# Graph network on one core: biases as TensorE products, one-hots from eight scalar comparisons

**Profiler page.** One profiled execution on the slowest core, in us unless ns is written; L12 is line 12 of the kernel. 1 busy time (PEld: TensorE's weight loads), 2 busy tenths in 40 slices (PEclk: granted clock), 3 DMA queues, 4 the chain that ended last, 5 costly groups with the idle time before them and its releaser, 6 DMA issues.

```text
span 4098.0 us, 57740 instructions
## 1 busy us (share of the span) xinstructions
PE 3010.3 (73%) x18158; PEld 2735.5 (67%) x18158; DVE 1296.8 (32%) x2524; ACT 776.7 (19%) x1499; POOL 3050.5 (74%) x3166
## 2 busy tenths in 40 slices
PE   0877778778787787787767777777777777777777
PEld 0766767667676676776756666666666666666666
DVE  6233333333333333333322222222222222222222
ACT  2011011101101010110122222222222222222222
POOL 5777777777777777777757777777777777777776
PEclk9966565665655556656678888888888888888887
DMA  6222222222222222222222222222222222222222
GB/s 150 56 61 60 66 61 60 63 63 61 60 63 63 61 61 65 61 61 63 64 58 65 69 67 67 67 69 67 67 66 69 67 67 66 69 67 66 67 69 56
DMA packets 257701, 271.20 MB, mean 66 GB/s; under 512 B 117080, under 2 KB 203266, under 8 KB 257604
## 3 DMA queue, kind: packets, MB, share of 16 engines
q0 software_dynamic: 100096, 205.00, 19.2%
q1 hardware_dynamic: 144348, 59.42, 6.2%
q10 hardware_dynamic: 13225, 6.40, 0.6%
HBM read 244.89 MB, written 25.66 MB: 66 GB/s over the span
## 4 chain that ended last, share of the span: by engine, by line
POOL 71%; issue 25%; SPq 1%; PE 1%; DMA 1%; POOLq 0%; DVE 0%; ACT 0%; DVEq 0%; ACTq 0%
POOL gath L461 71%; SPq L318 1%; SPq L182 0%; POOLq L470 0%; DMA node_x<-in_x 0%; PE psum L971 0%; POOLq L459 0%; PE psum L997 0%; DVE stats L651 0%; DMA gath<-h_table,idst 0%; DMA idst<-in_ids 0%; DMA hi_row<-hi_table 0%; DMA gath<-a_table,idst 0%; PE psum L1017 0%; PE psum L1024 0%
## 5 line engine op out<-in xcount | busy, mean ns | idle before, releaser
L461 POOL DMA_INDIRECT gath<-a_table,idst x1564 | 1524.9, 975 | 504.9 <-issue 476.3
L461 POOL DMA_INDIRECT gath<-h_table,idst x1564 | 1496.5, 957 | 492.7 <-issue 476.0
L971 PE MATMUL psum<-onehot,gath 128*128 128x112 f32 x6256 | 1237.4, 379 | 454.4 <-DVE gath L781 453.3
L971 PEld LDWEIGHTS psum<-onehot,gath 128*128 128x128 f32 x6256 | 1163.7, 286 | 495.2 <-DVE gath L781 494.9
L781 DVE TENSOR_TENSOR gath<-gath,psum 128x1024 f32<-128x1024 f32 x392 | 477.5, 1218 | 2685.6 <-DMA gath<-h_table,idst 1223.8
L952 PE MATMUL psum<-w_rbf_s,lhs 6*128 6x128 f32 x3128 | 594.0, 362 | 75.7 <-DMA lhs<-in_rbf 75.7
L952 PEld LDWEIGHTS psum<-w_rbf_s,lhs 6*128 6x128 f32 x3128 | 545.0, 266 | 109.2 <-DMA lhs<-in_rbf 75.7
L935 PE MATMUL psum<-ident_h,onehot 128*112 128x128 bf16 x1564 | 166.5, 268 | 465.8 <-DVE onehot L769 465.8
L935 PEld LDWEIGHTS psum<-ident_h,onehot 128*112 128x112 bf16 x1564 | 138.8, 170 | 495.6 <-issue 495.6
L955 PE MATMUL psum<-win_b,lhs 128*128 128x128 f32 x3128 | 441.4, 298 | 2.8 <-ACT lhs L602 2.8
L769 DVE TENSOR_TENSOR onehot<-rel,iota_w 128x896 f32<-128x896 f32 x392 | 427.0, 1089 | 14.4
(11 more groups left out here) (85 smaller groups left out, 1474.3 us busy)
## 6 DMA issues: line engine op xcount, KB each, us to landing
gath<-h_table,idst POOLq DMA_INDIRECT x1564, 2.5
gath<-a_table,idst POOLq DMA_INDIRECT x1564
lhs<-in_ef SPq DMA_DIRECT2D x195, 64.0 KB, 2.0
win_b<-b_table SPq DMA_DIRECT2D x196, 56.0 KB, 1.8
idst<-in_ids SPq DMA_DIRECT2D x390, 8.0 KB, 1.6
node_x<-in_x SPq DMA_DIRECT2D x5, 1120.0 KB
b_table<-node_h ACTq DMA_DIRECT2D x25, 224.0 KB
a_table<-node_h SPq DMA_DIRECT2D x25, 224.0 KB
```

The source lines that it names most:

```text
L461: pool.indirect_dma_start(out=gath[0:rows, r, t, :], out_offset=None, in_=table, in_offset=bass.IndirectOffsetOnAxis(ap=idst[0:rows, r, t: ...
L971: last = nc.tensor.matmul(ps_sum, gath[0:rows, r, t, :], onehot[0:rows, r % 2, t, :], start=(t == 0), stop=(t == k - 1))
```

**Old kernel.**

| | before |
|---|---|
| time, median of 3 | 4103.5 us (4098.97 to 4103.73) |
| span of the profiled execution | 4098.0 us |
| the profiled execution's own time | not listed apart; the timed ones took 4098.97 to 4103.73 us |
| busy GpSimd (POOL) | 3050.5 us, 74% |
| busy TensorE (PE) | 3010.3 us, 73% |
| busy VectorE (DVE) | 1296.8 us, 32% |
| busy ScalarE (ACT) | 776.7 us, 19% |
| chain that ended last | POOL 71%, issue 25%, all else 4% |

**Computes.**

```python
h = relu(layernorm(x))                       # x: [12500, 128]
rbf_emb = edge_attr_6 @ W_rbf.T
out = zeros_like(x).at[dst].add(h[src] * rbf_emb)
x = x + (silu(out @ W1.T + b1) @ W2.T + b2)  # layer 0

h = relu(layernorm(x))
msg = silu(concat([h[src], h[dst], edge_attr_16]) @ M1 + mb1) @ M2 + mb2
agg = segment_sum(msg, dst)
x = x + (silu(concat([h, agg]) @ M3 + mb3) @ M4 + mb4) + h   # layer 1
```

**Modification.** The bias of layer 0 is no longer added to all of `x` by five operations of VectorE ahead of the edges, nor that of layer 1 by one operation per block. Each becomes a product of a row of ones with the bias row, which TensorE puts into the accumulator ahead of a block's four products. The one-hot of a chunk, so far one comparison of two broadcast tensors (896 elements per partition), is built by eight comparisons of 112 elements each, of `iota_w` with one scalar per partition.

```diff
-        b2_s = sb("b2_s", [ROWS, HID])
+        b2_s = sb("b2_s", [1, HID])
         mb1_s = sb("mb1_s", [ROWS, HID])
-        mb4_s = sb("mb4_s", [ROWS, HID])
+        mb4_s = sb("mb4_s", [1, HID])
+        ones_row = sb("ones_row", [1, ROWS])
...
-                nc.vector.tensor_tensor(onehot[0:rows, r % 2, 0:k, :],
-                                        rel[0:rows, r % 2, 0:k].unsqueeze(2).broadcast_to([rows, k, WINDOW]),
-                                        iota_w[0:rows, :].unsqueeze(1).broadcast_to([rows, k, WINDOW]),
-                                        ALU.is_equal).then_inc(onehot_ready[layer], 1)
+                for t in range(k):
+                    last = nc.vector.tensor_scalar(onehot[0:rows, r % 2, t, :], iota_w[0:rows, :],
+                                                   rel[0:rows, r % 2, t:t + 1], None, ALU.is_equal)
+                last.then_inc(onehot_ready[layer], 1)
...
                 xb = node_tiles(node_x, j * BT, BT)
-                nc.vector.tensor_tensor(xb, xb, h_buf, ALU.add).then_inc(xh_step, 1)
-                dve.wait_ge(xh_step, j + 1)
-                xv = xb.rearrange("p (j f) -> p j f", f=HID)
-                nc.vector.tensor_tensor(xv, xv, mb4_s[:, :].unsqueeze(1).broadcast_to([ROWS, BT, HID]), ALU.add
-                                        ).then_inc(xh_ready, 1)
+                nc.vector.tensor_tensor(xb, xb, h_buf, ALU.add).then_inc(xh_ready, 1)
...
-            for n in range(PIECES):
-                dve.wait_ge(h_ready, act_blocks_done(n))
-                dve.wait_ge(pool_h_ready, n + 1)
-                if n == PIECES - 1:
-                    dve.wait_ge(dve_h_ready, 1)
-                xv = node_tiles(node_x, n * PIECE_TILES, PIECE_TILES).rearrange("p (j f) -> p j f", f=HID)
-                nc.vector.tensor_tensor(xv, xv, b2_s[:, :].unsqueeze(1).broadcast_to([ROWS, PIECE_TILES, HID]),
-                                        ALU.add).then_inc(bias_added, 1)
+            dve.wait_ge(h_ready, act_blocks_done(PIECES - 1))
+            dve.wait_ge(pool_h_ready, PIECES)
             dve.wait_ge(acc_zeroed, 1)
 
             dve.wait_ge(zeros_stored, 16)
-            dve.wait_ge(bias_added, PIECES)
...
-            def block_product(j, into, weights, finished):
+            def block_product(j, into, weights, bias, finished):
 
+                nc.tensor.matmul(into.rearrange("p (j f) -> p j f", f=HID), ones_row[:, :],
+                                 bias[:, :].unsqueeze(1).broadcast_to([1, BT, HID]), start=True, stop=False)
                 for t in range(BT):
                     last = nc.tensor.matmul(into[:, t * HID:(t + 1) * HID], u_buf[:, t * ROWS:(t + 1) * ROWS],
-                                            weights, start=True, stop=True)
+                                            weights, start=False, stop=(t == BT - 1))
                 last.then_inc(finished, 1)
```

More of the change, by code:

```diff
@@ L209, in gnn_kernel @@
         h_stored = sem("h_stored")
-        bias_added = sem("bias_added")
         summed = sems("summed", 2)
@@ L238, in gnn_kernel @@
         h2_ready = sem("h2_ready")
-        xh_step = sem("xh_step")
         xh_ready = sem("xh_ready")
@@ L331, in _ @@
                               (m4_s[:, :], m4), (b1_s[:, :], b1), (mb3_s[:, :], mb3), (mb2_s[:, :], mb2),
-                              (b2_s[:, :], b2.partition_broadcast(ROWS)), (mb1_s[:, :], mb1.partition_broadcast(ROWS)),
-                              (mb4_s[:, :], mb4.partition_broadcast(ROWS))):
+                              (b2_s[:, :], b2), (mb1_s[:, :], mb1.partition_broadcast(ROWS)),
+                              (mb4_s[:, :], mb4)):
                 sp.dma_start(tile, src).then_inc(weights_loaded, 16)
@@ L428, in _ @@
             nc.gpsimd.memset(ones_h[:, :], 1.0).then_inc(consts_ready, 1)
+            nc.gpsimd.memset(ones_row[:, :], 1.0).then_inc(consts_ready, 1)
             nc.gpsimd.memset(ident[:, :], 0.0).then_inc(ident_zero, 1)
@@ L733, in _ @@
             nc.vector.tensor_copy(span_i[:, :], span_max[:, :]).then_inc(span_ready, 1)
-            dve.wait_ge(consts_ready, 3)
+            dve.wait_ge(consts_ready, 4)
             last = OCTET * OCTETS - LAST_LEAD
@@ L918, in _ @@
             pe.wait_ge(weights_loaded, 16 * N_WEIGHTS)
-            pe.wait_ge(consts_ready, 3)
+            pe.wait_ge(consts_ready, 4)
             pe.wait_ge(ident_ready, 2)
@@ L1030, in block_part0 @@
                     pe.wait_ge(ht_copied, done(j))
-                    block_product(j, ps_w2, w2_s[:, :], w2_done)
+                    block_product(j, ps_w2, w2_s[:, :], b2_s, w2_done)
                 if s == 5:
@@ L1043, in block_part1 @@
                     pe.wait_ge(y_ready, done(j))
-                    block_product(j, ps_w4, m4_s[:, :], w4_done)
+                    block_product(j, ps_w4, m4_s[:, :], mb4_s, w4_done)
             def edge_sweeps(layer, block_part, parts, last_parts):
```

**Effect.** The kernel now needs 1.2% less time.

The changed kernel takes 4051.93 us (median of 4 runs, 4049.46 to 4055.22) against 4101.24 us for the kernel before (median of 4 runs, one more than in the table ahead of the change): 1.2% less, ratio 0.9882, 95% interval 0.9868 to 0.9896. 4210 us had been forecast, so a slower kernel; the measured time lies near the lower end of the stated range, 4045 to 4420 us.

The account below looks back on a forecast made before the run. GpSimd's gathers were taken to set the time. From 4103.5 us, 11 for the first gather and 50 for excess came off and 176 for the new burst went on: about 4215, forecast as 4210 us, between 4045 and 4420.

Parts of the forecast that it names:

- a rival that the forecast itself named: Layer 0 and 1 comparisons: they do not disturb the gathers, both gains stand, about 4042 us; a faster kernel had chance 0.24.
- What bounds the kernel: Whole kernel: GpSimd's 3128 gathers, one about every 1.25 us, set the time; TensorE and VectorE count only where they hold it up.
- The first gather: Start of the edges: without the five first-bias additions it no longer takes 12.06 us instead of 0.94; about 11 us saved.
- The excess of the other gathers: All gathers but the first: some 63 us excess, mostly from comparisons and additions with two on-chip inputs; 50 us taken off.
- The cost of the new burst: Eight scalar comparisons per chunk: a burst meets about two gathers, costing 0.45 us per chunk, 176 us over 392 chunks.
- The row behind it: Profile row: a subtraction with a scalar per partition took 0.45 us against a median 0.225, so the form shares something with GpSimd.
- The other row behind the term: Profile row: eight scalar-form operations took 2.19 us beside four of GpSimd's own, each engine getting its turns.

**Why the prediction was wrong.**

4210 us had been forecast, a slower kernel, and 4051.9 us measured against 4101.2, a faster one. The measured time lies inside the range of 4045 to 4420 us, because its lower end stood close to a rival that the forecast itself named and gave less weight: scalar comparisons that do not disturb the gathers at all, 4042 us. The sum itself went the other way.

**The main cause of the measured gain.** GpSimd's gathers set the time, and the old one-hot comparison had both of its inputs in SBUF, the on-chip memory that also holds the gathers' row numbers. A gather that began with over 0.2 us of such a comparison left did not finish until 0.82 us after its end. In layer 1 that stretched 98 gathers beyond 1.2 us, and the gathers of that layer took 48.1 us more than at 0.944 us each. With eight scalar comparisons it was 7.8 us. With the comparisons alone changed the kernel went from 4101.3 to 4060.1 us, with the biases alone to 4087.8 us, with both to 4051.9 us. That it was the second input is shown by one more run: a single comparison of the same 1.09 us that read its second input from PSUM, the memory of TensorE's accumulators, held up none of 195 gathers.

**What bounds the kernel: right.** The step was that GpSimd's gathers set the time and the other engines count only where they hold it up. The chain of waits is GpSimd's before and after (71%, and 25% "issue", mostly the gaps between its gathers). 52 us more of busy TensorE and 166 us more of VectorE have no share in it.

**The first gather: right.** The step was that five additions of the first bias on VectorE, back to back and with two inputs in on-chip memory, held up the first gather, and that about 11 us would go. It went from 12.06 to 1.26 us, 10.8 us less.

**The excess of the other gathers: right.** 50 of 63 us were taken off for comparisons and additions with two inputs in SBUF. Against the median gather, 0.944 us, the excess was 57 us rather than 63. Nearly all of the 48.1 us in layer 1 was the one-hot's, and in layer 0 the comparisons had about 4 us and the additions of the second bias 5.5 us, which the residual addition that stays partly took over (3.7 us).

**The cost of the new burst: the step that failed.** The sum had 176 us for it: three hand-overs of 0.15 us in each of 392 chunks, 0.45 us per chunk. Measured, it is 0.05 us. After the change the gathers have 22.1 us of excess without the first one of each layer, of them 3.7 beside the residual addition, so some 19 us are the burst's, and a second burst of eight in every chunk added 18.4 us. The number of meetings was right: 780 gathers overlapped a burst, two in every chunk as forecast, but each lost 0.025 us on average. With 19 in place of 176 the sum would have been 4101 - 11 - 50 + 19 = about 4059 us, against 4052.

**Why it was mis-sized.** The row behind it was read for the wrong engine. A subtraction with a scalar per partition had taken 0.45 us instead of 0.225, ending with the gather beside it; but that gather took its usual 0.94 us. The row showed VectorE waiting for GpSimd, and it was charged to GpSimd. All such subtractions of the kernel before (ns, minimum, median, maximum):

```profile
L764 DVE TENSOR_SCALAR rel<-idst,win_lo x392: 220/225/476, 87.3 to 4076.4; 128x8 f32<-128x8 int32 x196
```

The 27 of them that began 0.48 to 0.56 us into a gather all took 0.40 to 0.46 us and ended with it, and those gathers took 0.940 to 0.947 us. After the change the comparisons show the same: those that began 0.48 to 0.56 us after a gather did took 0.44 us in the median, against 0.27. VectorE had the time, since it idles for gathered rows, and its bursts as wholes grew by only some 17 us in all. A gather that began in a burst took 0.94 to 1.06 us, the first one apart. The other row behind the term, eight scalar operations in 2.19 us beside four of GpSimd's, showed the two engines taking turns, but not at what price for a gather; the 0.15 us for one turn was an estimate from it, and no run shows such a price.

**Two inputs in SBUF, on the page and in the trace.** The Trainium skill's page "SBUF — State Buffer", section "Who interferes with whom", says that a VectorE instruction with two SBUF inputs contends with a GpSimd instruction that reads SBUF. The trace agrees for the gathers: they were held with two such inputs, and in no case of 195 with one. The same section of the Trainium skill infers that descriptor generation (here GpSimd's work for a gather) is not stalled by `tensor_tensor`, since it needs the write interface. The measurement differs for these indirect gathers (1.64 us beside such a comparison, 0.94 otherwise), and decides. That section of the Trainium skill also says that `tensor_scalar` can enter modes that contend, and that the loser is then blocked for the whole instruction. The trace agrees only in part: scalar comparisons that began 0.48 to 0.56 us into a gather took 0.44 us, but those that began in its first 0.4 us took their usual 0.27. No run here shows which mode the comparisons ran in.

**What to carry to other kernels.**

Where GpSimd's gathers set the time, look for operations of VectorE that run beside them with both inputs in SBUF, and count the gathers that are longer than the usual one: their excess is the most that is to be gained. What such an operation costs depends on when it begins: the same comparison cost the gathers 48 us in layer 1 and about 4 in layer 0, where it had nearly ended when the next gather came. Reading a constant input from PSUM took the cost away in layer 1 (none of 195 gathers held, and the layer's gathers summed to 1475.6 us instead of 1524.9). The scalars per partition took most of it there (1484.2 us), but in layer 0 their bursts cost 11 us where the old comparisons had cost 4. When two engines meet in a row, ask first which of the two was longer than usual, and charge the wait to that one.

**What the hardware showed that was not expected.**

Back-to-back operations of VectorE with two inputs in SBUF leave a gather no opening between them: beside five additions of about 2.8 us each the first gather took 12.06 us, ending about 1 us after the last, while eight scalar comparisons in a row let the gathers that began in them through in 0.94 to 1.06 us (the first of all took 1.26).

The delay of a gather by a comparison of two tensors depends on nothing but what is left of it: the gather ends 0.82 us after the comparison's end, or takes 0.944 us if that is longer. So with up to 0.13 us left it loses nothing, and with 0.82 us left it loses 0.69.

The other way round it is the form with a scalar per partition that waits. The scalar comparisons of over 0.30 us ended 0.98 us after the start of the latest gather (median), so about when it ended. The comparison of two tensors was never held by a gather: all 390 of full size took 1.09 us, also the 63 that began 0.56 to 0.80 us into one. So a gather was held by what VectorE had under way when it began, and in its later half it held VectorE's scalar form, but not the form with two tensors.
